# Cross-attention and expert layer: norm and query projection in four token blocks between the keys of the first batch

### What is the reference?

```python
x = x + attention(layernorm(x), ctx, ctx, mask, Wq, Wk, Wv, Wo)  # x (32, 56, 256), ctx (32, 1500, 256)
#   16 query heads in 4 groups of keys, head size 16
#   w = softmax(Q K / 4 + slope[h] * (key - query), masked); out = (w V) Wo
x = x + moe(layernorm(x))      # 32 experts, top 6, and a shared one: 256 -> 96 (192) -> 256
```

### What does the change do?

The norm, the transposes and the query projection are done in blocks of 512 tokens (three of 512, one of 256), all 16 heads at once, in the order of the list `FIRST`, which mixes them with the three thirds of keys of batch 0. Each block goes through a ring of buffers to `q_parts` and from there to `qst`, with a semaphore for each block. Masking the queries of batches 0 and 1 waits for the first block alone. ScalarE applies the norm's scale and shift; VectorE did. The loads at the start come from three engines: x, the mask, the identity and the query weights from SyncE, the key weights and the contexts of batches 0 and 1 from ScalarE, the constant rows and small weights from GpSimd. The load of the context of batch 2, which stood before the last third of keys, follows the last block.

```diff
+FIRST = [("ln", 0), ("tq", 0), ("ln", 1), ("pq", 0), ("cx", 0), ("kv", 0, 0), ("kv", 0, 1),
+         ("tq", 1), ("pq", 1), ("vt", 0), ("cx", 1), ("ln", 2), ("kv", 1, 0), ("kv", 1, 1),
+         ("tq", 2), ("pq", 2), ("vt", 1), ("cx", 2), ("ln", 3), ("kv", 2, 0), ("kv", 2, 1),
+         ("tq", 3), ("pq", 3)]
...
         @block.sync
+            sync.dma_start(xnat[:, 0:4, :], x_nat[0:512].rearrange("(n p) d -> p n d", p=128)).then_inc(x_in[0], 16)
             sync.dma_start(maskin, mask).then_inc(mask_in, 16)
-            sync.dma_start(xnat, x_nat.rearrange("(n p) d -> p n d", p=128)).then_inc(x_in, 16)
...
+            sync.dma_start(xnat[:, 4:NT, :], x_nat[512:T].rearrange("(n p) d -> p n d", p=128)).then_inc(x_in[1], 16)
...
+            def move_queries(t):
+
+                t0, ts = QBLK[t]
+                for m in range(2):
+                    k = 2 * t + m
+                    sync.wait_ge(q_cut, 3 * (k + 1))
+                    sync.dma_start(q_parts[t, :, m * 128:m * 128 + 128, 0:ts].rearrange("n r t -> r n t"),
+                                   qring[k % NRING][:, :, 0:ts]).then_inc(qw_done[k % NRING], 16)
+                for m in range(2):
+                    k = 2 * t + m
+                    sync.wait_ge(qw_done[k % NRING], 16 * (k // NRING + 1))
+                for band, n in enumerate(QBANDS):
+                    sync.dma_start(qst[band * DH:band * DH + DH, :, t0:t0 + ts],
+                                   q_parts[t, n, :, 0:ts].rearrange("(d h) t -> d h t", h=H)).then_inc(qst_in[t], 16)
...
-            for m in range(2):
-                sync.wait_ge(q_cut, 3 * NBLK * (m + 1))
-                sync.dma_start(q_parts[m], qparts[m]).then_inc(qw_done, 16)
-                sync.wait_ge(qw_done, 16 * (m + 1))
-                if m == 1:
-                    sync.dma_start(kst[1][EXTRA:MASKROW, :, :], c_krows).then_inc(rows_in, 16)
-                for band, n in enumerate(QBANDS):
-                    sync.dma_start(qst[band * DH:band * DH + DH, m * 8:m * 8 + 8, :],
-                                   q_parts[m, :, n].rearrange("(d h) t -> d h t", h=8)).then_inc(qst_in, 16)
+            for w in FIRST:
+                if w[0] == "pq":
+                    move_queries(w[1])
+                elif w[0] == "kv" and w[2] == 1:
+                    move_keys(-2, 0, w[1], False)
+            load_ctx(2, 0)
+
+            sync.dma_start(kst[1][EXTRA:MASKROW, :, :], c_krows).then_inc(krows1_in, 16)
...
         @block.tensor
-            first_batch(part)
-
-            for n in range(NT // 2):
-                turn(xnat, n, sbk, xt_ready, xn_done, 0)
-            pe.wait_ge(xt_done, NT // 2)
-            pe.wait_ge(wq_in, 16)
-            for m in range(2):
-                for t in range(NBLK):
...
+            for w in FIRST:
+                if w[0] == "tq":
+                    for n in block_pairs(w[1]):
+                        turn_x(n)
+                elif w[0] == "pq":
+                    project_q(w[1])
+                elif w[0] == "kv":
+                    if w[1] == w[2] == 0:
+                        pe.wait_ge(wkv_cut[1], 1)
+                    project(0, 0, w[1], w[2])
+                elif w[0] == "vt":
+                    turn_v(0, 0, w[1])
...
         @block.scalar
+            act.dma_start(wkv[:, :, :], w_kv.rearrange("(h p) n -> p h n", p=128)).then_inc(wkv_in, 16)
+            for p in range(2):
+                act.dma_start(kvin[p][:, :, :], ctx_tr[p].rearrange("(h p) k -> p h k", p=128)) \
+                    .then_inc(kvin_in[p], 16)
...
+            def scale_x(t):
+
+                tiles = block_tiles(t)
+                c = slice(tiles[0], tiles[-1] + 1)
+                act.wait_ge(var_done, t + 1)
+                nc.scalar.activation(std[:, c], var[:, c], ACT.Sqrt).then_inc(std_done, 1)
+                act.wait_ge(shift_done, t + 1)
+                for n in tiles:
+                    nc.scalar.activation(xnat[:, n, :], xnat[:, n, :], ACT.Identity, bias=shift[:, n:n + 1],
+                                         scale=rstd[:, n:n + 1]).then_inc(xn_done, 1)
...
         @block.gpsimd
+            pool.dma_start(kst[0][EXTRA:MASKROW, :, :], c_krows).then_inc(rows_in, 16)
+            pool.dma_start(qst[EXTRA:ROWS, :, :], c_qrows).then_inc(rows_in, 16)
...
-                        pool.wait_ge(qst_in, 16 * 2 * NBAND)
+                        pool.wait_ge(qst_in[0], 16 * NBAND)
                         take_q(0, 0)
                         take_q(1, 1)
```

More of the change, by code:

```diff
@@ L105, with block_tiles, block_pairs @@
 QBANDS = [0, 0, 0, 1, 1, 2]
+QBLK = [(t, min(512, T - t)) for t in range(0, T, 512)]
+NQB = len(QBLK)
+NRING = 4
+FIRST = [("ln", 0), ("tq", 0), ("ln", 1), ("pq", 0), ("cx", 0), ("kv", 0, 0), ("kv", 0, 1),
+         ("tq", 1), ("pq", 1), ("vt", 0), ("cx", 1), ("ln", 2), ("kv", 1, 0), ("kv", 1, 1),
+         ("tq", 2), ("pq", 2), ("vt", 1), ("cx", 2), ("ln", 3), ("kv", 2, 0), ("kv", 2, 1),
+         ("tq", 3), ("pq", 3)]
+def block_tiles(t):
+    return range(QBLK[t][0] // 128, (QBLK[t][0] + QBLK[t][1]) // 128)
+def block_pairs(t):
+    return range(QBLK[t][0] // 256, (QBLK[t][0] + QBLK[t][1]) // 256)
 NBAND = len(QBANDS)
@@ L154, in build @@
         rstd = sb("rstd", [128, NM], F32)
+        shift = sb("shift", [128, NM], F32)
         newt = sb("newt", [128, NM], F32)
@@ L169, in build @@
         early = ExitStack()
-        qparts0 = sb("qparts0", [128, 3, T], BF16, early)
+        qring0 = sb("qring0", [128, 3, 3, 512], BF16, early)
         early.close()
@@ L188, in build @@
         maskb = probs[1][:, :].bitcast(BF16)[0:B, 0:NK]
-        qf = [sb(f"qf{p}", [128, BLK], F32, att) for p in range(2)]
-        qres = sb("qres", [128, BLK], F32, att)
+        qf = [sb(f"qf{p}", [128, 512], F32, att) for p in range(2)]
+        qres = sb("qres", [128, 512], F32, att)
+        qring1 = sb("qring1", [128, 3, 512], BF16, att)
         ssum, srec = (qf[p][:, 0:224] for p in range(2))
@@ L196, in build @@
         xnT = attn_flat[:, NT * D:NT * D + 2 * T].rearrange("p (h t) -> p h t", h=2)
-        qparts = [qparts0[:, :, :],
-                  attn_flat[:, 0:3 * T // 2].bitcast(BF16).rearrange("p (n t) -> p n t", n=3)]
+        qring = [qring0[:, 0], qring0[:, 1], qring0[:, 2], qring1]
         att.close()
@@ L243, in build @@
         k_parts = nc.dram_tensor("k_parts", (2, 3, DH * G, NK), BF16, kind="Internal").ap()
-        q_parts = nc.dram_tensor("q_parts", (2, 128, 3, T), BF16, kind="Internal").ap()
+        q_parts = nc.dram_tensor("q_parts", (NQB, 3, DH * H, 512), BF16, kind="Internal").ap()
         mask_bias = nc.dram_tensor("mask_bias", (B, NK), BF16, kind="Internal").ap()
         alive_row = nc.dram_tensor("alive_row", (B, 1), F32, kind="Internal").ap()
-        x_in = sem("x_in")
+        x_in = [sem("x_first_in"), sem("x_rest_in")]
         wkv_in = sem("wkv_in")
@@ L255, in build @@
         rows_in = sem("rows_in")
+        krows1_in = sem("krows1_in")
         mask_cut = sem("mask_cut")
@@ L262, in build @@
         std_done = sem("std_done")
+        shift_done = sem("shift_done")
         xn_done = sem("xn_done")
@@ L268, in build @@
         q_cut = sem("q_cut")
-        qw_done = sem("qw_done")
-        qst_in = sem("qst_in")
+        qw_done = [sem(f"qw_done{n}") for n in range(NRING)]
+        qst_in = [sem(f"qst_in{t}") for t in range(NQB)]
         kvin_in = [sem("kvin_in0"), sem("kvin_in1")]
@@ L322, in build @@
         block = ctx.enter_context(nc.Block())
-        def first_batch(part):
-            part(-2, -1, 0, kv=True)
         def over_batches(eng, part):
@@ L368, in _ @@
         def _(sync):
-            def load_kvin(p):
-                sync.dma_start(kvin[p][:, :, :], ctx_tr[p].rearrange("(h p) k -> p h k", p=128)) \
-                    .then_inc(kvin_in[p], 16)
+            sync.dma_start(xnat[:, 0:4, :], x_nat[0:512].rearrange("(n p) d -> p n d", p=128)).then_inc(x_in[0], 16)
             sync.dma_start(maskin, mask).then_inc(mask_in, 16)
-            sync.dma_start(xnat, x_nat.rearrange("(n p) d -> p n d", p=128)).then_inc(x_in, 16)
             sync.dma_start(ident[:, :], c_ident).then_inc(wkv_in, 16)
-            sync.dma_start(wkv[:, :, :], w_kv.rearrange("(h p) n -> p h n", p=128)).then_inc(wkv_in, 16)
-            load_kvin(0)
             sync.dma_start(wq[:, :, :], w_q.rearrange("(h p) n -> p h n", p=128)).then_inc(wq_in, 16)
[L379 to L384, removed]
+            sync.dma_start(xnat[:, 4:NT, :], x_nat[512:T].rearrange("(n p) d -> p n d", p=128)).then_inc(x_in[1], 16)
             sync.wait_ge(mask_cut, 3)
@@ L392, in _, with move_keys @@
                 .then_inc(alive_in, 16)
+            def move_keys(b, p, t, now):
+                k0, ks = THIRD[t]
+                k = 3 * (b + 2) + t
+                sync.wait_ge(k_cut, 3 * k + 3)
+                for a, z in [(0, 1), (1, 3)]:
+                    if now and a == 1:
+                        sync.wait_ge(st_ready, NC * b + 4 * t + 4)
```

(197 more changed lines are left out.)

### Where does the old version spend its time?

The page is one execution under the profiler, slowest core; times in us unless marked ns, Lnnn a source line. Parts: engine busy times, 40 slices in busy tenths (PEclk is TensorE's granted clock), DMA queues, the critical chain, the costliest instruction groups (busy, mean ns, idle before and its releaser), DMA issues.

```text
span 1381.1 us, 27336 instructions
## 1 busy us (share of the span) xinstructions
PE 1260.5 (91%) x8836; PEld 836.6 (61%) x8836; DVE 1023.9 (74%) x1835; ACT 738.4 (53%) x1182; POOL 841.3 (61%) x655
## 2 busy tenths in 40 slices
PE   2705999999999999999999999996999999999998
PEld 1401555555555555555555555446888888888886
DVE  8404787878788787877878788657777777777776
ACT  2501677777677777767676777624333333333332
POOL 5301677787777778777777877104555555555454
PEclk9855999999999999999999999996999999999999
DMA  7795254544445454444545445720000000000000
GB/s 209 167 140 122 56 154 120 156 124 139 135 122 157 117 156 124 126 147 120 156 117 159 122 119 154 295 104 1 1 1 0 14 1 1 13 0 0 13 0 13
DMA packets 80198, 133.72 MB, mean 97 GB/s; under 512 B 9694, under 2 KB 68862, under 8 KB 79359
## 3 DMA queue, kind: packets, MB, share of 16 engines
q1 hardware_dynamic: 80164, 133.28, 35.1%
HBM read 110.12 MB, written 23.12 MB: 96 GB/s over the span
## 4 chain that ended last, share of the span: by engine, by line
PE 75%; DVE 8%; DMA 6%; issue 4%; ACT 4%; SPq 1%; POOL 1%; ACTq 0%; POOLq 0%; DVEq 0%
PE stp L690 18%; PE sbk L512 13%; PE obk L497 11%; PE misc L524 9%; PE stp L484 7%; PE obk L676 5%; PE misc L676 4%; DVE maxp L1079 4%; PE misc L534 3%; ACT probs L728 2%; DMA q_parts<-attn 2%; PE stp L596 2%; DMA qst<-q_parts 2%; PE sbk L693 2%; DMA alive_row<-some 1%
## 5 line engine op out<-in xcount | busy, mean ns | idle before, releaser
L1079 DVE TENSOR_REDUCE maxp<-sbk 112x1 f32<-112x512 f32 (+1 forms) x768 | 487.6, 668 | 118.2 <-PE sbk L512 113.5
L728 ACT ACTIVATE probs<-stp 128x896 f32<-128x896 f32 (+1 forms) x384 | 352.1, 918 | 66.9 <-PE stp L484 64.1
L512 PE MATMUL sbk<-kst,qs 109*112 109x512 bf16 (+1 forms) x768 | 305.8, 404 | 56.1 <-POOL qs L870 46.5
L879 POOL TENSOR_TENSOR cxp<-kvin,cxp 128x1024 fp32r<-128x1024 f32 (+1 forms) x96 | 223.5, 2328 | 107.2 <-ACT cxp L754 106.9
L690 PE MATMUL stp<-x2parts,wgup 128*128 (+1 forms) x1248 | 275.0, 369 | 0.7 <-issue 0.7
L946 POOL TENSOR_TENSOR wgup<-wmoe,wgup 128x512 fp32r<-128x512 f32 x106 | 136.7, 1290 | 195.4 <-ACT wgup L817 195.4
L690 PEld LDWEIGHTS stp<-x2parts,wgup 128*128 128x128 f32 x1248 | 235.6, 189 | 22.8 <-issue 1.0
L497 PE MATMUL obk<-probs,vaug 128*32 128x224 f32 (+1 forms) x3072 | 225.3, 365 | 2.4 <-ACT probs L728 0.4
L512 PEld LDWEIGHTS sbk<-kst,qs 109*112 109x112 bf16 x768 | 99.2, 129 | 194.9 <-DVE maxp L1079 117.0
L484 PE MATMUL stp<-qb,kst 109*128 109x224 bf16 (+1 forms) x1536 | 212.5, 261 | 0.7 <-DVE qb L1052 0.7
L524 PE MATMUL misc<-cxp,wkvp 128*128 128x512 f32 (+1 forms) x576 | 194.8, 449 | 20.1 <-POOL cxp L915 16.9
(11 more groups left out here) (123 smaller groups left out, 1388.9 us busy)
## 6 DMA issues: line engine op xcount, KB each, us to landing
kvin<-ctx_tr SPq DMA_DIRECT2D x33, 1500.0 KB, 6.3
kst<-k_parts SPq DMA_DIRECT2D x64, 192.0 KB
k_parts<-kparts SPq DMA_DIRECT2D x64, 128.0 KB, 3.1
kst<-k_parts SPq DMA_DIRECT2D x64, 128.0 KB
kst<-k_parts SPq DMA_DIRECT2D x32, 178.5 KB
qst<-q_parts SPq DMA_DIRECT2D x12, 448.0 KB, 15.1
wmoe<-w_moe SPq DMA_DIRECT2D x2, 2688.0 KB, 20.7
wmoe<-w_moe SPq DMA_DIRECT2D x2, 2304.0 KB, 14.8
```

The lines of the kernel that those rows point to most:

```text
L512: pe.matmul(sbk[u % 2][0:TQ, 0:ks], qs[n][:, q * TQ:q * TQ + TQ], kst[n][:, q // 2, k0:k0 + ks], start=True, stop=True).then_inc(s_ready, 1)
L728: nc.scalar.activation(probs[c % 2][0:ks, :].rearrange("k (a n) -> k a n", a=2), stp[c % 2][0:ks, :, 0:448], ACT.Exp).then_inc(exp_done, 1)
L879: nc.gpsimd.tensor_tensor(dst[1][:, :, 0:ks], src, dst[0][:, :, 0:ks], ALU.subtract) \
L1079: nc.vector.tensor_reduce(maxp[:, q, t:t + 1], sbk[w[1] % 2][0:TQ, 0:THIRD[t][1]], AX_X, ALU.max).then_inc(max_done, 1)
```

### How long did it take before?

| | |
|---|---|
| median of 3 runs | 1386.18 us (1383.39 to 1386.23) |
| profiled execution | 1382.79 us |
| its span | 1381.1 us |
| TensorE busy | 1260.5 us (91% of the span) |
| VectorE, ScalarE, GpSimd busy | 1023.9, 738.4, 841.3 us |
| start of the first maxima (first instruction that reads `qs`) | 115.3 us |
| start of the first scores | 136.0 us |

### Faster or slower?

Run time went up by 1.3%.

| | before | after |
|---|---|---|
| median | 1384.88 us (4 runs) | 1402.74 us (4 runs) |
| ratio to before | | 1.0128 (95% interval 1.0114 to 1.0141) |
| span of the profiled execution | 1381.1 us | 1400.0 us |
| first maxima (first instruction that reads `qs`) | 115.3 us | 133.3 us |
| from there to the end of the span | 1265.8 us | 1266.7 us |

The kernel is 17.9 us slower, and the start alone accounts for it: the maxima begin 18.0 us later, and what follows takes as long as before, to within 0.9 us.

A forecast was written before the change was run, and what follows sets the result against it. One DMA queue in program order was taken to bound the start: first reload at 31 us + reloads 46 + gaps 30 + last load 6 + cut 3 = 116 against 113.5, about 3 us slower: 1389 us, range 1376 to 1397.

The forecast's parts named there:

- The direction: Whole kernel: about 3 us slower, 1389 us; chances faster 0.30, same 0.26, slower 0.44.
- the path of the waits: Before the first scores: one DMA queue in program order bounds the kernel, up to GpSimd's masking of the first queries.
- first reload of queries begins: Start of the kernel: the first block's parts written at about 28 us, their reload begun at about 31 instead of 58.
- four reloads, three gaps between them, the load of batch 2's context behind the last: DMA queue at the start: reloads 46 us, three gaps of some 10 us each, batch 2's context load 6 us.
- its cut, then the masking: GpSimd, after batch 2's context lands: 3 us for cutting its first third, ahead of masking the queries.
- masking starts: End of the start: 31 + 46 + 30 + 6 + 3 = 116 us against 113.5 before.
- the first term: Start of the kernel: the first block's reload begins at about 31 us instead of 58, the wait for all of x removed.
- The gaps and the rate: Query reloads: 46 us kept for their bytes; key write, its reload and next query write add some 10 us per gap.
- The last load: Batch 2's context, queued behind the last block: 6 us, and GpSimd masks only after cutting its first third, 3 us.
- the expected gain: Start of the kernel: the first block's reload begins at about 31 us instead of 58, and batch 0 needs only that block.
- The other side: Gaps overlap reloads or early blocks come sooner: last load lands near 100 us, kernel about 1375 us; chance of faster 0.30.

### Why was the prediction wrong?

The direction and the path of the waits were right, the size was not: 3 us slower was forecast (1389 us, at most 1397), 17.9 us were measured. The forecast was a sum along one path, and the trace gives each of its terms.

| step as predicted | predicted | measured |
|---|---|---|
| first reload of queries begins | 31 us | 45.1 us |
| four reloads, three gaps between them, the load of batch 2's context behind the last | 46 + 30 + 6 = 82 us | 82.9 us |
| its cut, then the masking | 3 us | 3.4 us |
| masking starts | 116 us | 131.5 us |

**The step that failed is the first term**, that the first block's reload begins at 31 us. It took the change to remove the wait for all of x, and it had no term for the new order of the loads. The runs show that the wait stayed. The first reload was issued 15.9 us after the rest of x had landed in the changed kernel (29.2 to 45.1 us) and in all five variants that kept the order of its steps, because ScalarE takes the first block's queries only behind the norm of the second block, which needs that rest.

And the rest of x landed late. In the kernel before, x came ahead of everything but the mask, and all of it was in place at 8.9 us. In the changed kernel GpSimd's queue starts the constant query rows at 2 us, ahead of most of x. They go to only 13 partitions, as 13 packets of 56 KB that last 7 to 8 us each. From 9 to 16 us they left 30 GB/s for the other loads; the identity landed at 19.8 us, and ScalarE, which waited for it, could not take the first norm's root before; the rest of x landed at 29.2 us. With the load of these rows issued at 21 us instead, the same stretch ran at 400 GB/s, the rest of x landed at 20.8 us, the first reload was issued at 36.75 us, and the kernel took 1393.8 us instead of 1402.7. So 8.4 of the 14.1 us by which the term was short are shown to come from the place of these rows, with the order of the steps as it is.

For the remaining 5.7 us the trace names the path, but no run returned them. With the second block's norm moved behind the first block's projection too, the first write went out 4.7 us earlier, but the reload only 0.8, as the rows were on their way then. In that trace VectorE had cut the whole first block by 26.1 us; with the 2.5 us that the last half of the write took to land in the changed kernel, the reload could begin at about 29 us. That is an estimate: the first block with neither in its way was not run.

The Trainium skill, SBUF — State Buffer, section "Door 1: The DMA port swizzle", says that a transfer's rate follows the number of SBUF ports that its partitions reach, and gives 104 to 109 GB/s for 16 partitions. This case's reloads to 16 partitions ran at 119 GB/s before, above both figures, and at 110 after. The Trainium skill, DMA: Bandwidth & Descriptors, section "Issuing engines are not separate DMA queues", says that transfers issued by SyncE, ScalarE and GpSimd run on the same 16 DMA engines. The trace agrees: SyncE's load of the rest of x landed 26.5 us after its issue with GpSimd's rows ahead and 18.1 us with them later.

**The gaps and the rate were right.** The forecast kept the rate of the reloads, 46 us in all, and put 10 us of other transfers between two blocks. Successive reloads were issued 23.6, 23.2 and 22.5 us apart; by the forecast, with 13 us of transfer for a full block, it was 23. This rests on the trace; no run took the gaps away.

**The last load was right, and is the main cause of the slowdown.** The forecast said that GpSimd's masking, though it needs only the first block, waits for the load of batch 2's context, which stands behind the last block. With the masking moved ahead of the cut of that load, and nothing else touched, the kernel took 1384.4 us, ratio 1.0002 to before: the loss is the 18.6 us from 112.9 to 131.5 us in which everything waited for the fourth block and the context of batch 2. With the load of batch 2's context alone put back at its old place, ahead of the last third of keys, it took 1389.9 us.

**Where the expected gain went.** The first block's reload was issued 12.6 us earlier than the first reload before (45.1 against 57.8 us), and the semaphore for batch 0 covers 512 of 1792 tokens. Yet even with the masking freed, the maxima started at 114.7 us against 115.3 before: GpSimd masks behind its cut of the next keys, and ScalarE's copy of these keys waited until 108 us for a key write behind the third block's reload in the same queue. The narrower wait was undone by the order of one queue, twice: by the load of batch 2's context, and behind it by this key write. With both shown delays out, masking freed and constant query rows late, the kernel took 1377.1 us, 0.5% less than before (ratio 0.9953, 0.9936 to 0.9971).

**The other side** that the forecast named, early blocks bringing 1375 us, did not come in the change, and is about what it would give with both delays removed.

### What carries over to other kernels?

When a wait is narrowed to the first part of a transfer, list what else the waiting engine does ahead of that point in its own program order, and where the transfers for those steps stand in the queue: here GpSimd had one more cut to do first, and it cost 18.6 us. Then look whether a step of a later block stands ahead of the first block's in any engine's order: here the second block's norm tied the first reload to the landing of all of x. Loads moved to other issuing engines are not out of each other's way, so a slow load to few partitions belongs behind the loads that start the work, whichever engine issues it. To estimate such a start, count each load at the rate that its own partitions got in the trace, not at the rate of the whole stream.

### What did the runs show of the hardware that was not expected?

A load of 728 KB to 13 partitions, issued at 2 us by GpSimd, went as 13 packets of 56 KB, which lasted 7.0 to 8.1 us each. It left 30 GB/s for the other loads between 9 and 16 us, with most of the 1.3 MB of the rest of x and over 2 MB of context still to come from two other queues. Cut into 16 loads of 13 runs of 3.5 KB, it let the other queues through (244 GB/s in that stretch), but the rest of x still landed at 29.9 us (29.2 uncut). In the kernel before, the same load ran behind x and the first two contexts, with packets of 6.4 to 8.0 us between 17.8 and 26.4 us. What waited behind it there were the 512 KB of `wo`, which landed 22.0 us after their issue, and small loads: the 94 KB of mask bias took 21.4 us.
